# Expert and weight slot of three routed tiles in one packed integer, unpacked in TensorE's registers

**Profiler page.** One profiled execution on the slowest core, in us unless ns is written; L12 is line 12 of the kernel. 1 busy time (PEld: TensorE's weight loads), 2 busy tenths in 40 slices (PEclk: granted clock), 3 DMA queues, 4 the chain that ended last, 5 costly groups with the idle time before them and its releaser, 6 DMA issues. The chain is left out here.

```text
span 3335.4 us, 60575 instructions
## 1 busy us (share of the span) xinstructions
PE 2854.0 (86%) x17738; PEld 2505.9 (75%) x17800; DVE 2097.9 (63%) x5092; ACT 1673.4 (50%) x4311; POOL 1613.2 (48%) x1890
## 2 busy tenths in 40 slices
PE   5999999987677717999999998699999998767771
PEld 4888888876677716888888887588888887667771
DVE  6555555556455567887888886655555554745555
ACT  4555555544433305676666765555555554433330
POOL 2535344443570676676676765223232322357067
PEclk9999999999999968999999999799999999889995
DMA  3424243112561421000000000100000000256143
GB/s 131 160 80 149 94 142 101 56 64 97 187 219 58 142 77 36 1 20 8 17 11 7 14 1 1 39 1 14 14 14 14 13 1 2 96 192 218 55 139 101
DMA packets 149678, 232.39 MB, mean 70 GB/s; under 512 B 17586, under 2 KB 123699, under 8 KB 142963
## 3 DMA queue, kind: packets, MB, share of 16 engines
q1 hardware_dynamic: 91936, 113.57, 10.1%
q0 software_dynamic: 25312, 85.55, 8.3%
q10 hardware_dynamic: 32114, 29.24, 2.6%
HBM read 134.20 MB, written 94.11 MB: 68 GB/s over the span
## 5 line engine op out<-in xcount | busy, mean ns | idle before, releaser
L575 POOL TENSOR_TENSOR f2at_e<-f2at_e,f2at_rden 128x512 f32<-128x512 f32 (+3 forms) x256 | 176.3, 720 | 477.1 <-DVE f2at_rden L1019 477.1
L575 POOL TENSOR_TENSOR f1at_e<-f1at_e,f1at_rden 128x512 f32<-128x512 f32 (+3 forms) x256 | 176.3, 718 | 369.1 <-DVE f1at_rden L1019 361.0
L575 POOL TENSOR_TENSOR aa_e<-aa_e,aa_rden 128x512 f32<-128x512 f32 (+3 forms) x256 | 214.1, 864 | 138.4 <-DVE aa_rden L1026 138.4
L848 ACT ACTIVATE f1at_e<-f1at_s_ps,f1at_nmax 128x512 f32<-128x512 f32 (+3 forms) x256 | 132.7, 525 | 126.4 <-DVE f1at_nmax L993 126.4
L848 ACT ACTIVATE f2at_e<-f2at_s_ps,f2at_nmax 128x512 f32<-128x512 f32 (+3 forms) x256 | 132.7, 525 | 126.2 <-DVE f2at_nmax L993 126.2
L993 DVE TENSOR_REDUCE f1at_nmax<-f1at_s_ps 128x1 f32<-128x512 f32 (+3 forms) x256 | 113.2, 483 | 101.3 <-PE f1at_s_ps L701 101.3
L993 DVE TENSOR_REDUCE f2at_nmax<-f2at_s_ps 128x1 f32<-128x512 f32 (+3 forms) x256 | 113.1, 483 | 100.0 <-PE f2at_s_ps L701 99.9
L1010 DVE CUSTOM_DVE_ANT_0 aa_e<-aa_s_ps,block_mask 128x384 f32<-128x384 f32 (+3 forms) x256 | 120.5, 490 | 72.4 <-PE aa_s_ps L86 64.6
L1036 DVE TENSOR_TENSOR f2at_pt_lo<-f2at_t_ps,f2at_pt_hi 128x384 fp32r<-128x384 f32 (+1 forms) x192 | 103.7, 595 | 96.3 <-ACT f2at_pt_hi L866 96.3
L1036 DVE TENSOR_TENSOR f1at_pt_lo<-f1at_t_ps,f1at_pt_hi 128x384 fp32r<-128x384 f32 (+1 forms) x192 | 103.6, 595 | 96.2 <-ACT f1at_pt_hi L866 96.2
L972 DVE SCALAR_TENSOR_TENSOR aa_relu_z<-aa_exp_z,aa_relu_z 128x512 f32<-128x512 f32 x128 | 155.1, 1212 | 6.2 <-ACT aa_relu_z L837 6.2
(11 more groups left out here) (538 smaller groups left out, 11690.5 us busy)
## 6 DMA issues: line engine op xcount, KB each, us to landing
yrows<-f1at_zero SPq DMA_DIRECT2D x21, 1792.0 KB, 8.9
wsplit<-f1at_split_cut POOLq DMA_DIRECT2D x16, 1088.0 KB
f1m_ws<-wsplit SPq DMA_DIRECT2D x16, 1088.0 KB, 7.4
f2m_ws<-wsplit SPq DMA_DIRECT2D x16, 1088.0 KB, 7.4
yrows<-f1m_yo ACTq DMA_DIRECT2D x111, 128.0 KB
yrows<-f2m_yo ACTq DMA_DIRECT2D x111, 128.0 KB
f1at_split_raw<-wraw_in POOLq DMA_DIRECT2D x18, 608.0 KB, 6.3
wshared<-f1at_split_cut POOLq DMA_DIRECT2D x2, 1088.0 KB
```

The lines of the kernel that those rows point to most:

```text
L575: last = pool.tensor_tensor(w, w, rden[:, n % 2, int(linear), i:i + 1].to_broadcast([P, WIDTH[i]]), ALU.mult)
L848: last = act.activation(e[:, buf, E_AT[i]:E_AT[i] + WIDTH[i]], s_ps[:, (SU * n + unit) % S_BANKS, start:start + WIDTH[i]], ACT.Exp, bias=n ...
```

**Timings so far.**

| | us |
|---|---|
| median of 3 runs (3333.26 to 3341.24) | 3333.77 |
| the profiled execution's own time | 3336.94 |
| its span | 3335.4 |
| PE busy | 2854.0 (86%) |
| DVE busy | 2097.9 (63%) |
| ACT busy | 1673.4 (50%) |
| POOL busy | 1613.2 (48%) |

**Task.**

```python
logits = t @ gate_w.T
probs = jax.nn.softmax(logits, axis=-1)
topv, topi = jax.lax.top_k(probs, K)            # K = 6 of E = 16
topv = topv / jnp.sum(topv, axis=-1, keepdims=True)
cw = jnp.zeros((T, E), t.dtype).at[jnp.arange(T)[:, None], topi].add(topv)
g = jnp.einsum('td,eid->eti', t, eg_w)          # I = 176, d = 256
u = jnp.einsum('td,eid->eti', t, eu_w)
hh = jax.nn.silu(g) * u
routed = jnp.einsum('eti,edi,te->td', hh, ed_w, cw)
shared = jax.nn.silu(t @ sg_w.T) * (t @ su_w.T) @ sd_w.T
out = x + (routed + shared).reshape(b, s, d)
```

**Modification.** VectorE builds for each tile the number 16*e + slot + 1, packs three tiles' numbers into the bytes of one integer, and TensorE loads that integer once per three tiles. For every tile it shifts and masks the byte out. The byte itself is the bound of the wait for the weights, whose semaphore now counts 16 per expert; its low four bits less one are the slot. The separate lists of experts and slots are gone, and with them one signal.

```diff
@@ -46,7 +46,7 @@
 Y_ROWS = 1 + Y_TILES * P
 RETURNS = TOPK * TILES
 ZG, YO, HOT, LANDED = 56, 4, 4, 16
-W_SLOTS = 10
+W_SLOTS, PACKED = 10, 3
 RING = TILES + ZG
 IOTA_TILE, TOKEN_ID, PAD_ROW, LN_ROW, MINUS_ID, IOTA_P, E_ROW = (
     0, SLOT_TILES, SLOT_TILES + TILES, SLOT_TILES + TILES + 1, SLOT_TILES + TILES + 1 + D,
@@ -1235,11 +1235,11 @@
         base1 = sb("base1", [P, EXPERTS])
         reached = sb("reached", [P, EXPERTS])
         table = sb("table", [P, 2])
-        expert1 = sb("expert1", [1, SLOT_TILES], I32)
+        packed = sb("packed", [1, SLOT_TILES // PACKED], I32)
         y_tile = sb("y_tile", [1, SLOT_TILES], I32)
         tile_end = sb("tile_end", [1, EXPERTS], I32)
-        w_slot = sb("w_slot", [1, 2, SLOT_TILES], I32)
-        w_slot_f = sb("w_slot_f", [1, 2, SLOT_TILES])
+        w_slot_f = sb("w_slot_f", [1, 3, SLOT_TILES])
+        packed_f = sb("packed_f", [1, 2, SLOT_TILES // PACKED])
         rows = sb("rows", [P, SLOT_TILES], I32)
         slot1, cw, y_slot1, y_shift = (sb(name, [P, TILES, EXPERTS]) for name in ("slot1", "cw", "y_slot1", "y_shift"))
         shift = sb("shift", [P, EXPERTS])
@@ -1360,7 +1360,7 @@
 
             def confirm(e):
                 sp.wait_ge(w_in[e % 4], 16 * (e // 4 + 1))
-                sp.sem_inc(w_ready, 1)
+                sp.sem_inc(w_ready, 16)
 
             sp.dma_start(cst[:, :], cst_in).then_inc(loaded, 16)
             sp.dma_start(gate[:, :, :], gate_dram).then_inc(loaded, 16)
@@ -1540,8 +1540,8 @@
                     last = pe.transpose(bank[:, R_X[i % 2], P * k:P * k + P], ring(i)[:, P * k:P * k + P], ident[:, :])
                 last.then_inc(x_turned, 1)
 
-            def up(i, e1, slot):
-                pe.wait_ge(w_ready, e1)
+            def up(i, ready, slot):
+                pe.wait_ge(w_ready, ready)
                 pe.wait_ge(x_split, i + 1)
                 if i >= 2:
                     pe.wait_ge(gated, i - 1)
@@ -1607,22 +1607,27 @@
                     place_tokens(2 * (t - PLACE_AFTER))
                     place_tokens(2 * (t - PLACE_AFTER) + 1)
             shared_down(TILES - 1)
-            pe.wait_ge(experts_ready, 5)
+            pe.wait_ge(experts_ready, 4)
             pe.wait_ge(s_split, TILES)
             pe.wait_ge(s_added, TILES)
             pe.wait_ge(rows_ready, 1)
-            where = {}
+            where, held = {}, []
             turn_z(0)
             for i in range(SLOT_TILES + 3):
                 if i < SLOT_TILES:
-                    e1 = pe.value_load(expert1[0:1, i:i + 1], min_val=1, max_val=EXPERTS)
-                    where[i] = pe.value_load(w_slot[0:1, 0, i:i + 1], min_val=0, max_val=W_SLOTS - 1)
+                    if i % PACKED == 0:
+                        n = i // PACKED
+                        held = [pe.value_load(packed[0:1, n:n + 1], min_val=65793, max_val=(1 << 24) - 1)]
+                    ready = (held[0] >> (8 * (i % PACKED))) & 255
+                    where[i] = nc.s_assert_within(
+                        (ready & 15) - 1, 0, W_SLOTS - 1,
+                        skip_runtime_bounds_check_because="tile_rows packs a slot below W_SLOTS, plus 1, in these bits")
                 if 0 <= i - 2 < SLOT_TILES:
                     turn_h(i - 2)
                 if i + 1 < SLOT_TILES:
                     turn_z(i + 1)
                 if i < SLOT_TILES:
-                    up(i, e1, where[i])
+                    up(i, ready, where[i])
                 if i >= 3:
                     down(i - 3, where.pop(i - 3))
 
@@ -1878,8 +1883,6 @@
 
             def tile_rows():
                 dve.wait_ge(table_turned, 1)
-                dve.tensor_scalar(expert1[:, :], table_ps[:, 0, 0:SLOT_TILES], float(EXPERTS - 1), 1.0, ALU.min,
-                                  ALU.add).then_inc(experts_ready, 1)
                 dve.tensor_copy(y_tile[:, :], table_ps[:, 1, 0:SLOT_TILES]).then_inc(experts_ready, 1)
                 dve.tensor_scalar(shift[:, :], cum[:, 4, 7:7 + EXPERTS], -float(P), None, ALU.mult).then_inc(experts_ready, 1)
                 done(dve.tensor_scalar(w_slot_f[:, 0, :], table_ps[:, 0, 0:SLOT_TILES], float(EXPERTS - 1), None, ALU.min))
@@ -1887,7 +1890,17 @@
                 done(dve.tensor_scalar(w_slot_f[:, 1, :], w_slot_f[:, 0, :], float(W_SLOTS), -float(W_SLOTS), ALU.is_ge,
                                        ALU.mult))
                 settled()
-                dve.tensor_tensor(w_slot[:, 0, :], w_slot_f[:, 0, :], w_slot_f[:, 1, :], ALU.add).then_inc(experts_ready, 1)
+                done(dve.scalar_tensor_tensor(out=w_slot_f[:, 2, :], in0=w_slot_f[:, 0, :], scalar=17.0,
+                                              in1=w_slot_f[:, 1, :], op0=ALU.mult, op1=ALU.add))
+                settled()
+                field = w_slot_f[:, 2, :].rearrange("o (n k) -> o k n", k=PACKED)
+                done(dve.scalar_tensor_tensor(out=packed_f[:, 0, :], in0=field[:, 2, :], scalar=256.0,
+                                              in1=field[:, 1, :], op0=ALU.mult, op1=ALU.add))
+                settled()
+                done(dve.scalar_tensor_tensor(out=packed_f[:, 1, :], in0=packed_f[:, 0, :], scalar=256.0,
+                                              in1=field[:, 0, :], op0=ALU.mult, op1=ALU.add))
+                settled()
+                dve.tensor_scalar(packed[:, :], packed_f[:, 1, :], 65793.0, None, ALU.add).then_inc(experts_ready, 1)
 
             def slot_rows():
                 dve.wait_ge(hot_used, TILES)
...
```

More of the change, by code:

```diff
@@ L1380, in _ @@
             sp.wait_ge(rows_ready, 1)
-            sp.wait_ge(experts_ready, 5)
+            sp.wait_ge(experts_ready, 4)
             for e in range(RESIDENT_FIRST, EXPERTS):
@@ L1446, in _ @@
             pool.wait_ge(y_rows_ready, 1)
-            pool.wait_ge(experts_ready, 5)
+            pool.wait_ge(experts_ready, 4)
             for k in range(TOPK):
@@ L1713, in _ @@
                     name_tokens(2 * (t - PLACE_AFTER))
-            act.wait_ge(experts_ready, 5)
+            act.wait_ge(experts_ready, 4)
             act.sem_inc(stored_tiles, 1)
@@ L1899, in y_shifts @@
             def y_shifts():
-                dve.wait_ge(experts_ready, 5)
+                dve.wait_ge(experts_ready, 4)
                 done(dve.tensor_tensor(shift[:, :], shift[:, :], e_row, ALU.add))
```

**Effect.** New time over old: 0.9612, so faster.

The changed kernel takes 3207.46 us (3204.71 to 3208.11, three runs) against 3333.77 before: 126.3 us less, a ratio of 0.9612 with the interval 0.959 to 0.9635.

A forecast was written before the change was run, and what follows sets the result against it. TensorE was taken to pace the routed tiles: 81 x 0.40 = 32 us per phase plus about 3.5 us of GpSimd hold, twice 36 us is 72 us, VectorE's additions under 1 us; 3262 us expected, range 3220 to 3318.

The forecast's parts named there:

- Where the loss lay: Expert phases, TensorE: one gap per tile ahead of the first transpose of h, 0.64 of 2.67 us, spent on two register loads.
- The gain per tile, 0.40 us: TensorE's routed tiles: of the 0.64 us gap about 0.40 is won; 0.15 for arithmetic and 0.1 for the remaining load stay.
- The price of the arithmetic, 0.15 us: TensorE's sequencer, per tile: a shift, two masks and a subtraction, priced by no row, taken as about 0.15 us.
- How the gain reaches the end: Phase end follows GpSimd's first return: 81 x 0.40 = 32 us per phase, plus about 3.5 us from a shorter GpSimd hold.
- ScalarE and VectorE following: Expert tiles: both engines have idle time in each tile and should follow a period of 2.3 us.
- The packing on VectorE, under 1 us: VectorE's list making: the three small operations added earlier are worth under 1 us.
- The feared other side: TensorE's sequencer: arithmetic costs more than the loads or repeats per matmul; 0.35 us more per tile, 3390 us; slower 0.11.

**Why the prediction missed.**

**The main cause.** Before, TensorE's tile period in the expert loops was set by its instruction sequencer, not by its array and not by VectorE. Two register loads with their bounds checks took 1.3 us of the sequencer's 2.73 us per tile; the array needs 2.00. With one load per three tiles the sequencer needs about 1.87 us (an estimate: the 2.30 us measured with one load per tile, less two thirds of 0.65 us for a load). That is less than the array, and the loops run at the array's 2.00 us. With two loads per tile put back into the changed kernel, the packing, shifts and signals kept, the period was 3.10 us and the time 3422.16 us; with one load per tile it was 2.30 us and 3262.89 us; with the change as made, 2.00 us and 3207.46 us, against 3333.77 before.

**Where the loss lay: right.** The prediction read the gap ahead of the transposes of h as the register loads' work, against the wait list, which named VectorE's h. In the changed kernel that wait, 54.2 us in the second phase, is gone. With the same two loads set apart in the turn it fell to 23.6 us and the time stayed at 3334.49 us: the gap was where the loss showed, and the sequencer's work per tile was its cause.

**The gain per tile, 0.40 us: this is the step that failed.** It measured 0.73 us. The prediction read the gap from one tile as 0.64 us, a little low against the 0.73 that the loop gave back in the mean. Worse, it left 0.25 us of the gap standing: 0.15 for the shifts and masks, 0.1 for the load that stays. That treats every operation of the sequencer as time on the path. It is so only while the sequencer is the slower of the two. Once its work per tile falls below the array's 2.00 us, the rest of it is free: a load of 0.5 us from the start of the read to its assertion stands in the changed kernel's trace with no gap behind it. The gain is the difference to the next limit, the array's own matmuls, and not the difference between two sums of register work. The prediction could have read that limit: the array's matmuls without the gap were 2.67 - 0.64 = 2.03 us.

**The price of the arithmetic, 0.15 us: too low, and not from rows.** The prediction said that no row prices a shift, mask or subtraction on TensorE. The trace of the kernel before does hold register operations of TensorE's sequencer, in the attention stages (342 under L734, 32 ns each); of which kind, the rows don't say. With two loads per tile put back, when the sequencer sets the pace, the shifts and masks, 3.3 a tile in the mean, cost 0.37 us a tile, about 0.11 each. The two to three of the change would by that be 0.2 to 0.3 us (an estimate), if the sequencer still set the pace. The loads had rows too, under their source line: 302 ns for the read (the median), 151 and 18 for its check, about 0.65 us from one load to the next. They would have shown that the loads take 1.3 us, twice the gap, so that the array still had matmuls to do during half of that time.

**How the gain reaches the end: right.** The prediction let the phase's end follow GpSimd's first return of rows, which waits for about 81 turns of the loop: 81 x 0.73 = 59 us, and in the second phase it came 57.3 us earlier, in the first 53.7. One gather of GpSimd is also held while VectorE adds up the rows that have piled up. The prediction let this hold shrink by 3.5 us; in the second phase it shrank by 7.9, from 26.22 to 18.30 us. This is the same mis-sized term again: some 33 turns are left after the first return, and 33 x 0.73 = 24 us is the time of 19 gathers at 1.26 us. VectorE's uninterrupted run of adding rows back fell from 72 to 53, by 19. With 0.73 us and the measured 7.9 put in, the prediction's own sum is 2 x (59 + 7.9) = 134 us, against 126.3 measured.

**ScalarE and VectorE following: right, and further than asked.** They were expected to keep up with a tile every 2.3 us and keep up with one every 2.00.

**The packing on VectorE, under 1 us: right.** The operations that make the lists take 3.9 instead of 1.2 us, but from the first of them to the first up product it is 53.1 us instead of 53.0 in the second phase.

**The feared other side: not met, but not empty.** The prediction feared that the arithmetic would cost the sequencer more than the loads did, and make the kernel slower. It is not dearer, but 0.37 us a tile, as measured with two loads put back, is over half of a load's 0.65, and it is free only because the array is now the slower one.

**What to carry to other kernels.**

Ask the trace for an engine's own sequencer under the source line of every register load, address computation and semaphore wait, and compare two sums per turn of a loop: the sequencer's and the array's. Count the sequencer from the start of one operation to the start of the next: the recorded durations add up to only about 1.5 us of its 2.73 us a tile here, which would have looked like less than the array's 2.00. In this kernel the larger sum was the period; work taken from the sequencer counted until the other was reached and no further, and moving a load elsewhere in the turn gained nothing as long as the sequencer set the pace. A load that is read with bounds carries a check, 0.26 of a load's 0.65 us: leaving out one of two checks alone was worth 46.9 us here.

**What the runs showed of the hardware that was not expected.**

A read of one integer from SBUF into a register of TensorE took 0.30 us and its bounds check, 0.17 us of operations, added 0.26 us to the tile when the sequencer set the pace. These operations thus cost more than their recorded duration. The same holds for the arithmetic: a shift or mask is recorded with 36 ns (changed kernel, 3035 to 3037 us), but two of them start about 0.1 us apart:

```profile
L1544 PEldq ALU_OP  x2: 36/36/36, 3036.0 to 3036.1; - x2
```

PE's busy time can hide a starved array. With the same two loads set apart in the tile the time stayed (3334.49 us), while PE's busy time in 110 us rose from 86.60 to 98.73 us. With one load per tile a stretch of 110 us showed this:

```profile
2930.00:3040.00 110.00, 108.49 (x711) 96.39 (x710) 79.25 (x269) 46.44 (x143) 83.49 (x88) 1.00 0.76 245
```

The changed kernel, in a stretch of the same loop:

```profile
2900.00:3010.00 110.00, 108.79 (x809) 107.43 (x808) 87.87 (x300) 52.52 (x162) 83.48 (x88) 1.00 0.79 258
```

PE is busy 108.5 and 108.8 us, but 711 matmuls were done in one and 809 in the other; the weight loads' busy time, 96.39 and 107.43 us, follows the work. The Trainium skill's Perfetto Trace Analysis, "Identifying the Most-Contended Engine", says that the busy share of matmuls is not a good measure of how close TensorE is to its peak rate, because matmuls are pipelined, and names the busy share of the weight loads as one of two better ones. These rows agree.

Two of the three operations that VectorE runs to pack one row of 37 numbers took 1.32 and 1.20 us, the one before them 0.20 us (changed kernel); no run shows why:

```profile
2841.15 0.20 DVE L1897 SCALAR_TENSOR_TENSOR f2m_packed_f<-f2m_w_slot_f 1x37 f32<-1x37 f32 x1
2841.38 1.32 DVE L1900 SCALAR_TENSOR_TENSOR f2m_packed_f<-f2m_packed_f,f2m_w_slot_f 1x37 f32<-1x37 f32 x1
2842.74 1.20 DVE L1903 TENSOR_SCALAR f2m_packed<-f2m_packed_f 1x37 int32<-1x37 f32 x1
```

Open stays why one of a turn's two reads sometimes takes far longer. In the second phase of the kernel before it was the slot's, which came second (up to 762 ns, with a median of 308). It is not because it follows the other read directly: with the two set apart it was the expert's, at the head of the turn (up to 743 ns), while the slot's took 313 at most. With one load per tile the longest was 322 ns.
